# First convolution tap moved from ScalarE to VectorE, and a quantizing tail moved back in ScalarE's order

## The chip, the cores and the metric

The kernel runs on the 8 cores of one Trainium2 chip. Each core handles one of the 8 sequences (2048 tokens of 1024 channels) and all cores run the same program with the same weights. The metric is the device time in microseconds of the slowest core.

## The reference

One layer with an attention part and a feed-forward part, both fed by the same layer-normed input, and both added to x.

```python
xn = _layernorm(x, axis=-1)
x = x + attn(xn, wq, wk, wv, wo ...) + ffn(xn, w1, conv_w, conv_b, w2)

# attn: q, k, v = xn @ w.T + b, 16 heads of 64; softmax(q k^T / 8) v; @ wo.T + b

def bit_linear(x, w):        # act_quant: rows to 127 levels by their largest |x|
    xq = act_quant(x)        # weight_quant: weights to -1, 0, 1 times mean |w|
    wq = weight_quant(w)
    return einsum('bsd,hd->bsh', xq, wq)

h = bit_linear(xn, w1)                      # 1024 -> 4096
h = depthwise_conv1d(h, conv_w, conv_b)     # 3 taps along the sequence
h = silu(h)
y = bit_linear(h, w2)                       # 4096 -> 1024
```

## The kernel before

Everything is written out by hand: one function per engine and stage, and semaphores between them. Each engine works through its instructions in the order of the text. The stages are:

- **Stage 1** (`p1_*`, 16 tiles of 128 tokens): SyncE loads a tile of x (L169). VectorE computes the mean (L276 to L286), the reciprocal root and the normed tile (L288 to L300), its largest value and the scaled tile (L310 to L322), and copies transposed tiles out of PSUM (`evac`, L266). ScalarE does the sum of squares (L235), the square root (L244), and the rounding and rescaling of the quantized tile (`quant_tail`, L215 and L221). In the same stage ScalarE sums |w| over 64 chunks of w1 and w2 of 512 KB each, four chunks per tile: `wabs` (L206), after each of which it issues the load of the chunk two further on (`wdma`, L199). So two chunk loads are in flight at a time.
- **Stage 2 and 3** (`p23_*`): the q, k and v projections, scores, exp and context, with the quantizing of the weights between them. Then the output projection (`p35_*`).
- **Stage 4** (`p4_*`): the feed-forward part, in 4 blocks (`tb`) of 512 tokens. In a block TensorE makes 32 tiles of 128 hidden channels (`mm1_block`, L873, with two more columns at L878 for the right edge). The tile goes to one of two PSUM slots of `psA`; the slot may be filled again when the convolution of the tile two before is done (the wait at L871 on `p4cv`). Its weights come through a ring of two buffers, loaded by GpSimd (L1117) after the fill that used the buffer last.

The convolution of a tile takes three steps, each over 512 columns of the tile shifted by one: ScalarE writes `u_sb` = tap 0 times the tile (`op1_one`, L783), VectorE adds tap 1 (L1064) and tap 2 (L1069) in `conv_one`. ScalarE then applies silu (L794) into `h_act`. While VectorE convolves block `tb`, it also scales the tiles of block `tb - 1` (`quant_one`, L1080), which ScalarE rounds in two steps (L805, L810). After the seventh tile, and then after each fourth, VectorE takes the maximum of |h| over four more tiles into the running one (`amax_piece`, L1045 and L1049; the first of a block is L1041 alone). At the end of a block the maxima are turned into scales (`chain_block` on TensorE, `chain_v_block` on VectorE), and TensorE runs the second product of the block before (`mm2_block`, L920), for which half of the weights are loaded by ScalarE's queue (L834), behind its last silu of the block. The last block's second product stands alone (`mm2_block_last`, L942).

Of the kernel before, what the change touches and what calls it, by code (L numbers as in the profile page):

```python
# [17 lines left out]
NJC = DF // 128  # L18
# [15 lines left out]
def _build():  # L34
# [29 lines left out]
    def inc(name, by=1):  # L64
        sem(name); cnt[name] += by
        return cnt[name]
# [125 lines left out]
    def p1_scalar(s):  # L192
        NW = W1CH + W2CH

        def wdma(ch):
            if ch >= 2:
                s.wait_ge(sem("wabs"), ch - 1)
            src = w1_src(ch) if ch < W1CH else w2_src(ch - W1CH)
            s.dma_start(out=wf[:, (ch % 3) * 1024:(ch % 3 + 1) * 1024],  # L199
                        in_=src).then_inc(sem(f"wl{ch % 3}"), 16)  # L200
            inc(f"wl{ch % 3}", 16)

        def wabs(ch):
            acc = wsum1[:, ch:ch + 1] if ch < W1CH else wsum2[:, ch - W1CH:ch - W1CH + 1]
            s.wait_ge(sem(f"wl{ch % 3}"), 16 * (ch // 3 + 1))
            s.activation(out=wf[:, (ch % 3) * 1024:(ch % 3 + 1) * 1024],  # L206
                         in_=wf[:, (ch % 3) * 1024:(ch % 3 + 1) * 1024],
                         func=AF.Abs, accum_out=acc).then_inc(sem("wabs"), 1)
            inc("wabs")

        def quant_tail(i2):
            b2 = i2 % 2
            xnt2 = xn_t[:, b2 * 1024:(b2 + 1) * 1024]
            s.wait_ge(sem("p1q1"), i2 + 1)
            s.activation(out=xnt2, in_=xnt2, func=AF.Identity,  # L215
                         bias=meffneg[:, 0:1]).then_inc(sem("p1rt"), 1)
            inc("p1rt")
            s.wait_ge(sem("p1rt"), val("p1rt"))
            if i2 >= 2:
                s.wait_ge(sem("p1tpm"), 2 * i2 - 2)  # L220
            s.activation(out=xqb_t[:, b2 * 1024:(b2 + 1) * 1024], in_=xnt2,  # L221
                         func=AF.Identity,
                         scale=invsx[:, i2:i2 + 1]).then_inc(sem("p1xq"), 1)
            inc("p1xq")

        wdma(0); wdma(1)
        s.wait_ge(sem("p0v"), MEFF)
        for i in range(NT):
            b = i % 2
            if i >= 1:  # L230
                quant_tail(i - 1)
            s.wait_ge(sem(f"xl{b}"), 16 * (i // 2 + 1))
            if i >= 1:
                s.wait_ge(sem("p1sq"), i)
            s.activation(out=psA[:, 0:1024], in_=x_t[:, b * 1024:(b + 1) * 1024],  # L235
                         func=AF.Square,
                         accum_out=stt[:, b * 16 + 0:b * 16 + 1]).then_inc(sem("p1sq"), 1)
            inc("p1sq")
            for ch in (4 * i, 4 * i + 1):
                wabs(ch)  # L240
                if ch + 2 < NW:
                    wdma(ch + 2)
            s.wait_ge(sem("p1v"), 16 * i + 5)
            s.activation(out=stt[:, b * 16 + 3:b * 16 + 4],  # L244
                         in_=stt[:, b * 16 + 2:b * 16 + 3],
                         func=AF.Sqrt).then_inc(sem("p1sqrt"), 1)
            inc("p1sqrt")
            for ch in (4 * i + 2, 4 * i + 3):
                wabs(ch)
                if ch + 2 < NW:  # L250
                    wdma(ch + 2)
        quant_tail(NT - 1)
# [518 lines left out]
    def p4_scalar(s):  # L771
        s.wait_ge(sem("wqst0"), WQST0)
        s.wait_ge(sem("wqst1"), WQST1)

        def op1_one(tb, jc):
            r = tb * NJC + jc
            pslot = jc % 2
            ub = r % 3
            ps = psA[:, pslot * 1024:pslot * 1024 + 514]
            s.wait_ge(sem("p4m1"), r + 1)  # L780
            if r >= 3:
                s.wait_ge(sem("p4si"), r - 2)
            s.activation(out=u_sb[:, ub * 512:(ub + 1) * 512], in_=ps[:, 0:512],  # L783
                         func=AF.Identity, scale=cws[:, jc * 3 + 0:jc * 3 + 1],
                         bias=0.0).then_inc(sem("p4c1"), 1)
            inc("p4c1")

        def silu_one(tb, jc):
            r = tb * NJC + jc
            ub = r % 3  # L790
            s.wait_ge(sem("p4cv"), 2 * r + 2)
            if tb >= 1:
                s.wait_ge(sem("p4q"), (tb - 1) * NJC + jc + 1)
            s.activation(out=h_v[:, jc, 0:512],  # L794
                         in_=u_sb[:, ub * 512:(ub + 1) * 512],
                         func=AF.Silu, bias=cbc[:, jc:jc + 1]).then_inc(sem("p4si"), 1)
            inc("p4si")

        def round_one(tb, jc):
            r = tb * NJC + jc  # L800
            qs = r % 2
            s.wait_ge(sem("p4qa"), r + 1)
            if r >= 1:
                s.wait_ge(sem("p4q"), r)
            s.activation(out=qscr2[:],  # L805
                         in_=qscr[:, qs * 512:(qs + 1) * 512],
                         func=AF.Identity, bias=meff[:, 0:1]).then_inc(sem("p4qb"), 1)
            inc("p4qb")
            s.wait_ge(sem("p4qb"), val("p4qb"))
            s.activation(out=hq_v[:, jc, 0:512],  # L810
                         in_=qscr2[:],
                         func=AF.Identity, bias=meffneg[:, 0:1]).then_inc(sem("p4q"), 1)
            inc("p4q")

        def silu_block(tb):
            for jc in range(NJC):
                op1_one(tb, jc)
                if jc >= 2:
                    silu_one(tb, jc - 2)
                if tb >= 1:  # L820
                    round_one(tb - 1, jc)
            silu_one(tb, NJC - 2)
            silu_one(tb, NJC - 1)

        def w2q_block(tb):
            for co in range(2):
                for jc in range(NJC):
                    rr = (tb * 2 + co) * NJC + jc
                    b2 = rr % 4
                    if b2 >= 2:  # L830
                        continue
                    if rr >= 4:
                        s.wait_ge(sem("p4m2c"), rr - 3)
                    s.dma_start(out=w2q_sb[:, b2 * 512:(b2 + 1) * 512],  # L834
                                in_=w2q_d[jc * 128:(jc + 1) * 128,
                                          co * 512:(co + 1) * 512]).then_inc(
                                    sem(f"p4w2l{b2}"), 16)
                    inc(f"p4w2l{b2}", 16)

        silu_block(0)  # L840
        for tb in range(1, NTB):
            silu_block(tb)
            w2q_block(tb - 1)
        for jc in range(NJC):
            round_one(NTB - 1, jc)
            for co in range(2):
                idx = 2 * jc + co
                b2 = idx % 4
                if b2 >= 2:
                    continue  # L850
                s.wait_ge(sem("p4m2c"), 192 + idx - 3)
                s.dma_start(out=w2q_sb[:, b2 * 512:(b2 + 1) * 512],
                            in_=w2q_d[jc * 128:(jc + 1) * 128,
                                      co * 512:(co + 1) * 512]).then_inc(
                                sem(f"p4w2l{b2}"), 16)
                inc(f"p4w2l{b2}", 16)
    on("scalar", p4_scalar)

    def p4_tensor(t):
# [3 lines left out]
        def mm1_block(tb, jc0, jc1):  # L863
            for jc in range(jc0, jc1):
# [3 lines left out]
                ps = psA[:, pslot * 1024:pslot * 1024 + 514]  # L868
                t.wait_ge(sem(f"p4w1l{b}"), 16 * (r // 2 + 1))
                if r >= 2:  # L870
                    t.wait_ge(sem("p4cv"), 2 * (r - 1))  # L871
                for cc in range(NCH):
                    t.matmul(ps[:, 0:512],  # L873
                             w1q_sb[:, b * 1024 + cc * 128:b * 1024 + (cc + 1) * 128],
# [7 lines left out]
                mm.then_inc(sem("p4m1"), 1)  # L882
                inc("p4m1")

        def chain_block(tb):
            t.wait_ge(sem("p4sh"), 8 * tb + 1)
            for j in range(4):
                ao = AMX_OFF[j]
# [1 line left out]
                                 amax1[:, j * 128:(j + 1) * 128], identf[:])  # L890
            mm.then_inc(sem("p4sh"), 1)
            inc("p4sh")
            t.wait_ge(sem("p4sh"), 8 * tb + 4)
            for j in range(4):
                ao = AMX_OFF[j]
# [1 line left out]
                                 sh_cols[:, tb * 4 + j:tb * 4 + j + 1], identf[:])  # L897
            mm.then_inc(sem("p4sh"), 1)
            inc("p4sh")
            t.wait_ge(sem("p4sh"), 8 * tb + 6)  # L900
            for j in range(4):
                ao = AMX_OFF[j]
# [23 lines left out]

        def mm2_block_last(tb):
            t.wait_ge(sem("p4sh"), 8 * tb + 8)
            t.wait_ge(sem("p4cv"), 2 * (tb + 1) * NJC)
            t.wait_ge(sem("p4fin"), tb * 2 * 4)  # L930
            for jc in range(NJC):
                t.wait_ge(sem("p4q"), tb * NJC + jc + 1)
# [16 lines left out]
        mm1_block(0, 0, NJC)  # L949
        for tb in range(1, NTB):  # L950
            mm1_block(tb, 0, 2)
            chain_block(tb - 1)
            mm1_block(tb, 2, NJC)
            mm2_block(tb - 1)
        chain_block(NTB - 1)
        mm2_block_last(NTB - 1)
    on("tensor", p4_tensor)

    def p4_vec(v):
# [97 lines left out]
        def conv_one(tb, jc):  # L1057
# [2 lines left out]
            ub = r % 3  # L1060
            ps = psA[:, pslot * 1024:pslot * 1024 + 514]
            v.wait_ge(sem("p4m1"), r + 1)
            v.wait_ge(sem("p4c1"), r + 1)
            v.scalar_tensor_tensor(u_sb[:, ub * 512:(ub + 1) * 512],  # L1064
                                   ps[:, 1:513], cws[:, jc * 3 + 1:jc * 3 + 2],
                                   u_sb[:, ub * 512:(ub + 1) * 512],
# [178 lines left out]
```

## Time and profile before

| what | us |
|---|---|
| median of 2 runs | 2327.49 (2312.63 and 2342.36) |
| the profiled execution's own time | 2318.18 |
| its span, slowest core (core 4) | 2316.6 |
| spans of the 8 cores | 2297.0 to 2316.6 |
| stage 1, from the start to about | 229 |
| stages 2 and 3 | 230 to 1341 |
| output projection | 1341 to 1439 |
| stage 4 | 1439 to 2316 |

The span is the time from the first to the last instruction of a core. What lies around it is 2318.18 - 2316.6 = 1.6 us. No engine is busy for the whole span: TensorE 65%, ScalarE 50%, VectorE 41%. These are averages over stages, so each stage is read by itself. Durations in a row are those of one instruction; where two rows of one engine stand next to each other, the distance of their starts is what an instruction costs there with the semaphore between them.

### The profile page before, as it was taken

To read this page: it belongs to the slowest core of one execution; us is meant where nothing else is said; L and a number is where in the kernel's file an instruction comes from. 1 tells how busy PE (TensorE), PEld (TensorE's weight loads), DVE (VectorE), ACT (ScalarE), POOL (GpSimd) and SP (SyncE) were. 2 spreads that over 40 slices of the span, in tenths; PEclk is the share of its full clock that TensorE was granted. 3 is DMA by queue.
4 is the path that set the end of the run, shared out by engine and by line. 5 is a ranking of instruction groups with operands and counts; after the bars stand their busy time and mean duration, and the time that the engine had idled before them with its cause. 6 is when DMAs were issued, how large, how long until landed. Compare 5 with 4: busy or idle time off the path is not lost.

```text
span 2316.6 us, 24746 instructions; the slowest of 8 cores (2297.0 to 2316.6 us)
## 1 busy us (share of the span) xinstructions
PE 1497.4 (65%) x6986; PEld 556.8 (24%) x6986; DVE 944.1 (41%) x1360; ACT 1154.4 (50%) x1363; POOL 101.3 (4%) x193
## 2 busy tenths in 40 slices
PE   0111677777777777776776489656666657666766
PEld 0111222222222222222111123323222322322222
DVE  4565213233233233323222212677832781486033
ACT  4555047666667766667667400436610660265034
POOL 0000000000000000000000000111100110011000
PEclk9999879888899898989977789988887888888878
DMA  6665312221212111111111110222233224322434
GB/s 175 188 198 168 73 23 64 55 55 51 64 55 60 55 51 60 55 51 51 55 46 55 31 33 10 78 87 60 67 114 107 69 78 137 100 69 82 136 114 141
DMA packets 117956, 186.35 MB, mean 80 GB/s; under 512 B 44482, under 2 KB 77379, under 8 KB 117828
## 3 DMA queue, kind: packets, MB, share of 16 engines
q10 hardware_dynamic: 36864, 83.90, 11.9%
q0 software_dynamic: 16864, 50.35, 8.6%
q1 hardware_dynamic: 64100, 50.52, 7.3%
q8 instruction: 65, 1.06, 0.2%
q14 instruction: 63, 0.52, 0.1%
HBM read 167.95 MB, written 25.17 MB: 83 GB/s over the span
## 4 chain that ended last, share of the span: by engine, by line
PE 42%; ACT 19%; DVE 15%; issue 12%; DMA 10%; ACTq 1%; DVEq 1%; SPq 0%; POOL 0%; POOLq 0%
ACT probs L622 10%; PE psA L873 6%; PE psD L517 5%; PE psC L920 5%; PE psC L553 5%; PE psA L588 4%; DVE amax L1045 4%; DMA wf<-w_t 3%; DMA w2q_sb<-w2q_stage 3%; PE psC L557 3%; PE psA L731 3%; PE psD L529 3%; PE psC L567 2%; ACT wf L403 2%; DVE u_sb L1064 2%
## 5 line engine op out<-in xcount | busy, mean ns | idle before, releaser
L622 ACT ACTIVATE probs<-psA,bias_exp 128x1024 bf16<-128x1024 f32 x512 | 555.5, 1110 | 312.7 <-PE psA L591 306.4
L873 PE MATMUL psA<-xqT,w1q_sb 128*128 128x512 bf16 x1024 | 293.9, 438 | 157.0 <-DVE u_sb L1069 93.3
L553 PE MATMUL psC<-probs,vroll 128*65 128x512 bf16 x512 | 214.2, 418 | 166.4 <-ACT probs L622 158.7
L783 ACT ACTIVATE u_sb<-psA,cws 128x512 f32<-128x512 f32 x128 | 87.1, 681 | 267.4 <-PE psA L878 267.2
L920 PE MATMUL psC<-w2q_sb,hq 128*128 128x512 bf16 x576 | 168.9, 405 | 73.7 <-DMA w2q_sb<-w2q_stage 43.7
L591 PE MATMUL psA<-qroll,kroll 64*128 64x512 bf16 x512 | 214.9, 420 | 0.0
L588 PE MATMUL psA<-qroll,kroll 64*128 64x512 bf16 x512 | 214.8, 420 | 0.0
L557 PE MATMUL psC<-probs,vroll 128*65 128x512 bf16 x512 | 210.3, 411 | 0.0
L805 ACT ACTIVATE qscr<-qscr,meff 128x512 f32<-128x512 f32 x128 | 91.5, 715 | 229.6 <-DVE qscr L1080 215.4
L873 PEld LDWEIGHTS psA<-xqT,w1q_sb 128*128 128x128 bf16 x1024 | 101.1, 107 | 286.8 <-issue 218.7
L517 PE MATMUL psD<-xnT,wblk 128*128 128x512 bf16 x512 | 149.1, 422 | 11.1 <-DVE qroll L658 4.5
L652 DVE CAST vroll<-psD 128x256 bf16<-128x256 f32 x64 | 27.3, 427 | 262.2 <-PE psD L536 262.2
L1064 DVE SCALAR_TENSOR_TENSOR u_sb<-psA,cws,u_sb 128x512 f32<-128x512 f32 x128 | 95.8, 748 | 90.5 <-ACT u_sb L783 90.4
L553 PEld LDWEIGHTS psC<-probs,vroll 128*65 128x65 bf16 x512 | 57.0, 111 | 312.5 <-issue 312.5
L185 PE MATMUL psB<-identb_s,xqb_t 128*128 128x128 bf16 x128 | 16.2, 307 | 165.5 <-DVE xnT L266 165.5
L567 PE MATMUL psC<-denrow,onesr_s 1*64 1x512 f32 x64 | 55.4, 962 | 96.9 <-DVE denrow L692 96.9
L1014 DVE TENSOR_TENSOR out_t<-xr_t,y_attn 128x512 f32<-128x512 f32 x32 | 22.0, 688 | 228.6 <-PE psD L920 201.5
L666 DVE RECIPROCAL rtile<-psC 128x512 f32<-128x512 f32 x32 | 107.2, 3349 | 8.6 <-PE psC L569 8.6
L1045 DVE TENSOR_REDUCE amax<-h_act 128x512 f32<-128x2048 f32 x28 | 103.0, 3680 | 5.7 <-ACT h_act L794 5.7
L1080 DVE TENSOR_TENSOR qscr<-h_act,shb_sb 128x512 f32<-128x512 f32 x128 | 87.4, 684 | 39.1 <-ACT qscr L805 38.4
L529 PE MATMUL psD<-wvq,xnT 128*128 128x256 bf16 x512 | 92.9, 321 | 13.3 <-DVE vroll L652 12.2
L1069 DVE SCALAR_TENSOR_TENSOR u_sb<-psA,cws,u_sb 128x512 f32<-128x512 f32 x128 | 96.0, 750 | 13.3
(139 smaller groups left out, 1915.3 us busy)
## 6 DMA issues: line engine op xcount, KB each, us to landing
wf<-w_t ACTq DMA_DIRECT2D x128, 512.0 KB, 4.0
w1q_sb<-w1q_stage POOLq DMA_DIRECT2D x128, 256.0 KB, 2.9
w2q_sb<-w2q_stage SPq DMA_DIRECT2D x128, 128.0 KB, 2.2
w2q_sb<-w2q_stage ACTq DMA_DIRECT2D x128, 128.0 KB, 2.2
x_t<-x SPq DMA_DIRECT2D x16, 512.0 KB, 6.7
w1q_stage<-wqb SPq DMA_DIRECT2D x32, 256.0 KB, 2.6
w2q_stage<-wqb SPq DMA_DIRECT2D x32, 256.0 KB, 2.0
xr_t<-x POOLq DMA_DIRECT2D x32, 256.0 KB, 4.1
```

Source lines behind the costliest of these rows:

```text
L517: mm = t.matmul(psD[:, 0:512], wblk[:, off + cc * 128:off + (cc + 1) * 128], xnTv[:, cc, b * 512:(b + 1) * 512], start=(cc == 0), stop=(cc ...
L529: t.matmul(psD[:, 0:256], xnTv[:, cc, ti * 128:(ti + 1) * 128], wvq[:, (qv % 2) * 2048 + cc * 256:(qv % 2) * 2048 + (cc + 1) * 256], start ...
L553: t.matmul(psC[0:65, 0:512], v_v[:, qvj % 2, kcj, laj, 0:65], probs[:, pslot * 1024:pslot * 1024 + 512], start=(kcj == 0), stop=(kcj == NT ...
L557: mm = t.matmul(psC[0:65, 512:1024], v_v[:, qvj % 2, kcj, laj + 1, 0:65], probs[:, pslot * 1024 + 512:pslot * 1024 + 1024], start=(kcj == ...
L588: t.matmul(sA, kTv[0:64, hp % 2, kc * 128:(kc + 1) * 128], qTv[0:64, hp % 2, qb * 512:(qb + 1) * 512], start=True, stop=True, tile_positio ...
L591: mm = t.matmul(sB, kTv[64:128, hp % 2, kc * 128:(kc + 1) * 128], qTv[64:128, hp % 2, qb * 512:(qb + 1) * 512], start=True, stop=True, til ...
L622: s.activation(out=probs[:, pslot * 1024:(pslot + 1) * 1024], in_=psA[:, pp * 1024:(pp + 1) * 1024], func=AF.Exp, scale=0.125, bias=bias_e ...
L666: v.reciprocal(rtile[:], psC[:, 1024:1536]).then_inc(sem("p3nv"), 1); inc("p3nv")
L873: t.matmul(ps[:, 0:512], w1q_sb[:, b * 1024 + cc * 128:b * 1024 + (cc + 1) * 128], xqTv[:, cc, tb * 512:tb * 512 + 512], start=(cc == 0), ...
L920: mm = t.matmul(psm2, hq_v[:, jc, tt * 128:(tt + 1) * 128], w2q_sb[:, b2 * 512:(b2 + 1) * 512], start=(jc == 0), stop=(jc == NJC - 1))
L1045: v.reduce_max(amax2[:], hT[:, :, 4 * k:4 * k + 4], axis=AX, apply_absolute_value=True).then_inc(sem("p4fo"), 1)
L1064: v.scalar_tensor_tensor(u_sb[:, ub * 512:(ub + 1) * 512], ps[:, 1:513], cws[:, jc * 3 + 1:jc * 3 + 2], u_sb[:, ub * 512:(ub + 1) * 512], ...
```

## The change

Three things are edited.

1. `quant_tail(i - 1)` in stage 1 moves from the start of ScalarE's tile `i` to behind its first two weight chunks, ahead of the square root.
2. Tap 0 of the convolution moves from ScalarE (`op1_one`, gone) to VectorE, as a `tensor_scalar` at the head of `conv_one`, followed by a wait for its own result. It takes over the wait for the third silu before (`p4si`). `p4cv` now counts three steps for a tile, and all waits on it are scaled.
3. `chain_block` on TensorE is split into three functions that are called one behind the other; the order of instructions there stays.

```diff
@@ p1_scalar
         for i in range(NT):
             b = i % 2
-            if i >= 1:
-                quant_tail(i - 1)
             s.wait_ge(sem(f"xl{b}"), 16 * (i // 2 + 1))
...
                 if ch + 2 < NW:
                     wdma(ch + 2)
+            if i >= 1:
+                quant_tail(i - 1)
             s.wait_ge(sem("p1v"), 16 * i + 5)
@@ p4_scalar
-        def op1_one(tb, jc):
...
-            s.wait_ge(sem("p4m1"), r + 1)
-            if r >= 3:
-                s.wait_ge(sem("p4si"), r - 2)
-            s.activation(out=u_sb[:, ub * 512:(ub + 1) * 512], in_=ps[:, 0:512],
-                         func=AF.Identity, scale=cws[:, jc * 3 + 0:jc * 3 + 1],
-                         bias=0.0).then_inc(sem("p4c1"), 1)
-            inc("p4c1")
...
-            s.wait_ge(sem("p4cv"), 2 * r + 2)
+            s.wait_ge(sem("p4cv"), 3 * r + 3)
...
-                op1_one(tb, jc)
@@ p4_tensor
-                    t.wait_ge(sem("p4cv"), 2 * (r - 1))
+                    t.wait_ge(sem("p4cv"), 3 * (r - 1))
@@ conv_one
             v.wait_ge(sem("p4m1"), r + 1)
-            v.wait_ge(sem("p4c1"), r + 1)
+            if r >= 3:
+                v.wait_ge(sem("p4si"), r - 2)
+            v.tensor_scalar(u_sb[:, ub * 512:(ub + 1) * 512], ps[:, 0:512],
+                            cws[:, jc * 3 + 0:jc * 3 + 1], None,
+                            OP.mult).then_inc(sem("p4cv"), 1); inc("p4cv")
+            v.wait_ge(sem("p4cv"), val("p4cv"))
```

How ScalarE's program stands in stage 1, from the square root of tile 0 to that of tile 1. L244 is the root, L206 the sum of a weight chunk, L199 the load of a later one, L215 and L221 the tail, L235 the sum of squares. Before:

```order
L244 ACTIVATE stt<-stt 128x1
L206 ACTIVATE wf,wsum<-wf 128x1024
L199 DMA wf<-w_t 128x1024
L206 ACTIVATE wf,wsum<-wf 128x1024
L199 DMA wf<-w_t 128x1024
L215 ACTIVATE xn_t<-xn_t,meffneg 128x1024
L221 ACTIVATE xqb_t<-xn_t,invsx 128x1024
L235 ACTIVATE psA,stt<-x_t 128x1024
L206 ACTIVATE wf,wsum<-wf 128x1024
L199 DMA wf<-w_t 128x1024
```

With the change (L233 is now the sum of squares):

```order
L244 ACTIVATE stt<-stt 128x1
L206 ACTIVATE wf,wsum<-wf 128x1024
L199 DMA wf<-w_t 128x1024
L206 ACTIVATE wf,wsum<-wf 128x1024
L199 DMA wf<-w_t 128x1024
L233 ACTIVATE psA,stt<-x_t 128x1024
L206 ACTIVATE wf,wsum<-wf 128x1024
L199 DMA wf<-w_t 128x1024
L206 ACTIVATE wf,wsum<-wf 128x1024
L199 DMA wf<-w_t 128x1024
L215 ACTIVATE xn_t<-xn_t,meffneg 128x1024
L221 ACTIVATE xqb_t<-xn_t,invsx 128x1024
```

The two instructions of the tail now have two chunk sums and two load issues more ahead of them, and the square root directly behind them.

How VectorE's program stands in stage 4, at two tiles of a block behind the first one. Before (L1080 scales a tile of the block before, L1064 and L1069 are taps 1 and 2):

```order
L1080 TENSOR_TENSOR qscr<-h_act,shb_sb 128x512
L1064 SCALAR_TENSOR_TENSOR u_sb<-psA,cws,u_sb 128x512
L1069 SCALAR_TENSOR_TENSOR u_sb<-psA,cws,u_sb 128x512
L1080 TENSOR_TENSOR qscr<-h_act,shb_sb 128x512
L1064 SCALAR_TENSOR_TENSOR u_sb<-psA,cws,u_sb 128x512
```

With the change (the same three are now L1079, L1063 and L1068, and L1059 is tap 0):

```order
L1079 TENSOR_TENSOR qscr<-h_act,shb_sb 128x512
L1059 TENSOR_SCALAR u_sb<-psA,cws 128x512
L1063 SCALAR_TENSOR_TENSOR u_sb<-psA,cws,u_sb 128x512
L1068 SCALAR_TENSOR_TENSOR u_sb<-psA,cws,u_sb 128x512
L1079 TENSOR_TENSOR qscr<-h_act,shb_sb 128x512
L1059 TENSOR_SCALAR u_sb<-psA,cws 128x512
```

One instruction per tile has come in on VectorE, 128 in all, and as many have gone from ScalarE. The maxima (L1045, L1049) stand where they stood, behind the seventh tile and each fourth after it.

## Rows read from the trace of the kernel before

**Rows 1.** First line; two stretches: busy PE, PEld, DVE, ACT, POOL, PEclk, DMA share, GB/s.
```profile
span 2316.6 us, 24746 instructions; the slowest of 8 cores (2297.0 to 2316.6 us)
...
0.00:229.00 229.00, 29.82 (x237) 22.96 (x238) 125.60 (x341) 128.95 (x208) 0.82 (x5) 1.00 0.64 184
1439.00:2316.00 877.00, 575.15 (x3136) 251.60 (x3136) 468.79 (x620) 339.56 (x513) 84.62 (x158) 0.84 0.32 96
```

**Rows 2.** Timeline of ScalarE, one tile of stage 1 (start us, us, engine line op).
```profile
126.25 0.33 ACTq L199 DMA_DIRECT2D wf<-w_t  x1
...
128.35 0.20 ACT L244 ACTIVATE stt<-stt 128x1 f32<-128x1 f32 x1 [0.51 <-ACT wf L206]
129.62 1.06 ACT L206 ACTIVATE wf<-wf 128x1024 f32<-128x1024 f32 x1 [1.06 <-DMA wf<-w_t]
...
134.82 1.15 ACT L215 ACTIVATE xn_t<-xn_t,meffneg 128x1024 f32<-128x1024 f32 x1 [1.33 <-DVE xn_t L322]
...
138.21 1.04 ACT L206 ACTIVATE wf<-wf 128x1024 f32<-128x1024 f32 x1
...
141.52 0.20 ACT L244 ACTIVATE stt<-stt 128x1 f32<-128x1 f32 x1 [0.51 <-ACT wf L206]
```

**Rows 3.** Line L199 alone, 126 to 131.5 us: three chunk loads, issue to landing.
```profile
L199 ACTq DMA_DIRECT2D wf<-w_t x3: 334/334/362, 126.3 to 130.8; - x3
...
DMA to landing us min/median/max: 3.3/4.3/6.7
```

**Rows 4.** Line L244 alone: the 16 square roots of stage 1.
```profile
L244 ACT ACTIVATE stt<-stt x16: 202/203/203, 17.5 to 221.0; 128x1 f32<-128x1 f32 x16
```

**Rows 5.** Timeline of VectorE in stage 1, from one square root towards the next.
```profile
100.58 0.16 DVE L288 RECIPROCAL stt<-stt 128x1 f32<-128x1 f32 x1 [2.36 <-ACT stt L244]
...
111.58 0.15 DVE L286 TENSOR_SCALAR stt<-stt 128x1 f32<-128x1 f32 x1
```

**Rows 6.** Timeline of VectorE and TensorE in stage 4, block 1, four tiles.
```profile
1619.93 3.68 DVE L1045 TENSOR_REDUCE amax<-h_act 128x512 f32<-128x2048 f32 x1
...
1624.33 0.68 DVE L1080 TENSOR_TENSOR qscr<-h_act,shb_sb 128x512 f32<-128x512 f32 x1
1624.93 0.74 DVE L1064 SCALAR_TENSOR_TENSOR u_sb<-psA,cws,u_sb 128x512 f32<-128x512 f32 x1
...
1625.78 0.75 DVE L1069 SCALAR_TENSOR_TENSOR u_sb<-psA,cws,u_sb 128x512 f32<-128x512 f32 x1
...
1626.67 3.44 PE L873 MATMUL psA<-xqT,w1q_sb 128*128 128x512 bf16 x8 [3.57 <-DVE u_sb L1069]
...
1630.16 1.92 PE L873 MATMUL psA<-xqT,w1q_sb 128*128 128x512 bf16 x8
1630.45 0.69 ACT L783 ACTIVATE u_sb<-psA,cws 128x512 f32<-128x512 f32 x1 [1.15 <-PE psA L878]
...
1631.24 0.75 DVE L1064 SCALAR_TENSOR_TENSOR u_sb<-psA,cws,u_sb 128x512 f32<-128x512 f32 x1 [1.67 <-ACT u_sb L783]
```

**Rows 7.** Timeline, maxima that mark periods: two of block 0, one of block 1.
```profile
1474.51 3.68 DVE L1045 TENSOR_REDUCE amax<-h_act 128x512 f32<-128x2048 f32 x1
...
1546.41 3.67 DVE L1045 TENSOR_REDUCE amax<-h_act 128x512 f32<-128x2048 f32 x1
...
1682.07 3.65 DVE L1045 TENSOR_REDUCE amax<-h_act 128x512 f32<-128x2048 f32 x1
```

**Rows 8.** The nearest operation to the new one (line L658), and the page's group L1064.
```profile
L658 DVE TENSOR_SCALAR qroll<-psD,bqc x32: 749/750/752, 243.5 to 1122.9; 128x512 bf16<-128x512 f32 x32
...
L1064 DVE SCALAR_TENSOR_TENSOR u_sb<-psA,cws,u_sb 128x512 f32<-128x512 f32 x128 | 95.8, 748 | 90.5 <-ACT u_sb L783 90.4
```

**Rows 9.** Timeline, end of block 1: last tap, second product's first matmuls.
```profile
1687.88 0.75 DVE L1069 SCALAR_TENSOR_TENSOR u_sb<-psA,cws,u_sb 128x512 f32<-128x512 f32 x1
...
1691.48 1.44 PE L920 MATMUL psC<-w2q_sb,hq 128*128 128x512 bf16 x3 [8.67 <-DMA w2q_sb<-w2q_stage]
```

**Rows 10.** The page's DMA issues: KB each, median us from issue to landing.
```profile
w1q_sb<-w1q_stage POOLq DMA_DIRECT2D x128, 256.0 KB, 2.9
```

More of the change, by code:

```diff
@@ L773, in p4_scalar @@
         s.wait_ge(sem("wqst1"), WQST1)
-        def op1_one(tb, jc):
[L776 to L779, printed above, removed]
-            s.wait_ge(sem("p4m1"), r + 1)
-            if r >= 3:
-                s.wait_ge(sem("p4si"), r - 2)
-            s.activation(out=u_sb[:, ub * 512:(ub + 1) * 512], in_=ps[:, 0:512],
-                         func=AF.Identity, scale=cws[:, jc * 3 + 0:jc * 3 + 1],
-                         bias=0.0).then_inc(sem("p4c1"), 1)
-            inc("p4c1")
         def silu_one(tb, jc):
@@ L883, in mm1_block, with chain_s1 @@
                 inc("p4m1")
-        def chain_block(tb):
+        def chain_s1(tb):
             t.wait_ge(sem("p4sh"), 8 * tb + 1)
@@ L892, in chain_block, with chain_s2 @@
             inc("p4sh")
+        def chain_s2(tb):
             t.wait_ge(sem("p4sh"), 8 * tb + 4)
@@ L899, in chain_block, with chain_s3 @@
             inc("p4sh")
+        def chain_s3(tb):
             t.wait_ge(sem("p4sh"), 8 * tb + 6)
@@ L928, in mm2_block_last @@
             t.wait_ge(sem("p4sh"), 8 * tb + 8)
-            t.wait_ge(sem("p4cv"), 2 * (tb + 1) * NJC)
+            t.wait_ge(sem("p4cv"), 3 * (tb + 1) * NJC)
             t.wait_ge(sem("p4fin"), tb * 2 * 4)
@@ L951, in p4_tensor @@
             mm1_block(tb, 0, 2)
-            chain_block(tb - 1)
+            chain_s1(tb - 1)
+            chain_s2(tb - 1)
+            chain_s3(tb - 1)
             mm1_block(tb, 2, NJC)
             mm2_block(tb - 1)
-        chain_block(NTB - 1)
+        chain_s1(NTB - 1)
+        chain_s2(NTB - 1)
+        chain_s3(NTB - 1)
         mm2_block_last(NTB - 1)
```

## The prediction

> **What bounds the kernel now.** I read the page first, then busy time by stage, then the timelines of one tile of stage 1 and of one group of four tiles in stage 4. The change touches only these two stages: 229 and 877 of 2316.6 us [rows 1]. In neither is an engine busy throughout. In stage 1 the DMA share is 0.64 and ScalarE works 129 of 229 us; in stage 4 TensorE works 575 and VectorE 469 of 877. So both are bound by loops of waits, and I price the loops.
>
> Stage 1. The 16 square roots start from 17.5 to 221.0 us, one per 13.57 us [rows 4]. The tile shown takes 141.52 - 128.35 = 13.17 [rows 2]. There two waits alternate on ScalarE. After the square root it waits for a weight chunk (1.06 us), and before the tail it waits for VectorE's L322 (1.33 us): from root to tail 134.82 - 128.35 = 6.47 us are VectorE's chain. The chunk loads are the second loop. A load issued at 126.25 lands in 3.3 us and is summed at 129.62. The load issued behind that, some 1.2 us later, takes 6.7 us, as the 512 KB of x go over beside it [rows 3], and is summed at 138.21, 7.4 us after its issue, 0.7 more than it needed.
>
> Stage 4, blocks 1 to 3. A period is four tiles and one maximum. From 1619.93 to 1682.07 there are four periods of 15.54 us [rows 6, 7]. A maximum holds VectorE for 1624.33 - 1619.93 = 4.40 us. Meanwhile TensorE fills both slots, then stands still. It starts again at 1626.67, when VectorE has convolved one tile. This fill shows 3.44 us for eight matmuls, the next one 1.92, so the first runs at TensorE's lower level, after a stand of 3.57 us [rows 6]. VectorE catches up and waits 1.67 us for it. In block 0, without the scaling of the block before, five periods take 1546.41 - 1474.51, so 14.38 us each [rows 7].
>
> **The change part by part.** *The new instruction.* The trace has its like: L658 is a `tensor_scalar` of 128x512 f32 out of PSUM with a scale per partition, and takes 750 ns [rows 8]. Its result goes into the next step, so its cost is a start-to-start distance as from L1064 to L1069, which are as long: 1625.78 - 1624.93 = 0.85 us [rows 6]. Over 128 tiles that is 109 us of VectorE, the end of the range if nothing hid it. On the other side the row of L1064 has 90.4 us of waiting for ScalarE's tap 0 [rows 8], which is no longer waited for by name. If all of it went, 109 - 90 = 19 us were left. Neither end is right, since most of these waits are for TensorE's fill behind tap 0 and stay.
>
> A page differs here. The Trainium skill, "VectorE: DVE Perf Modes", the section on the TRN2 errata, gives 120 + 512 cycles at 0.96 GHz, 658 ns, for such an operation out of PSUM, and 172 + 512 cycles at 1.2 GHz, 570 ns, for the one on ScalarE that is removed. By it the move also goes to the dearer engine. The row says 750 ns, and the sum goes by the row; by the page it would be 0.09 x 128 = 12 us smaller.
>
> *A period in blocks 1 to 3.* The steps of a tile on VectorE are scaling 0.60 (1624.33 to 1624.93), the new tap 0 at 0.85, tap 1 at 0.85, and tap 2 at 0.66 to the next one's start. That last number is the 0.75 of its duration less the overlap with the next start, as between 1624.33 and 1624.93, where 0.68 shows as 0.60. A tile is 2.96, four are 11.84, and with the maximum the floor is 16.24 us. Now the waits, from the start of the maximum. The first tile's last tap ends at 4.40 + 0.60 + 0.85 + 0.85 + 0.75 = 7.45. TensorE starts 0.14 later (1625.78 + 0.75 against 1626.67), at 7.59. The fill at the lower level can be read after 1630.45 - 1626.67 = 3.78, at 11.37. VectorE, through with the second tile and the third scaling, is there at 4.40 + 2 x 2.96 + 0.60 = 10.92, so it waits 0.45. The fourth tile's fill starts at about 11.1, takes 2.3, and is there before VectorE wants it at 14.3. A period is 16.24 + 0.45 = 16.69, which is 1.15 more than 15.54. A block has six of them: 6.9 us.
>
> *The ends of these blocks.* At the head the first two results of tap 0 were made on ScalarE beside the scale chain; now the first costs 0.85 before TensorE may refill. The tiles before the first maximum go at the pace of fills and weight loads, which I cost at nothing further. At the foot the last tap ends 0.85 later. That is on the path: the weight loads of the second product stand behind ScalarE's silu of that tile (L1069 from 1687.88, first matmul at 1691.48, released by the landing of w2q_sb) [rows 9]. So a block is 6.9 + 0.85 + 0.85 = 8.6, and three are 26.
>
> *Block 0.* The fill at the lower level again starts 0.85 later. From its end on nothing changes, as VectorE's tap 0 takes the place of ScalarE's (1630.45 to 1631.24 is 0.79, against 0.85). That is 0.9 in each of six periods and 0.85 at the foot: 6 us. Stage 4: 26 + 6 = 32 us.
>
> *What ScalarE gains in stage 4.* 128 x 0.69 us go from it, but its silu and rounding wait for VectorE. I cost it at nothing. The split of `chain_block` moves nothing.
>
> *The tail in stage 1.* The wait for VectorE before the tail goes. The tail is now in the first chunk wait. The loop of loads decides. Counted from the issue at 126.25: 2.10 to the place of the root, 2.35 for the tail (L215 takes 1.15, L221 as long), root and gap 0.65, so the chunk starts at 5.1 and not at 3.4, with its 3.3 long landed. The next load is issued 1.25 later; it lands after L and takes 1.25 to the next issue. A tile is 5.1 + 1.25 + L + 1.25 = 7.6 + L. With L = 4.3, the other load in the rows, it is 11.9; with 6.7 it is 14.3 [rows 3]. VectorE's own floor, from 100.58 to 111.58 with the last step and the root behind it, is 11.4 [rows 5]. Against 13.57 over 15 tiles that is -25 to +11 us. The x load is issued behind L300, which follows the root as before, so it again meets this load, which is in the queue a little earlier. I take L = 6.0, so 13.6: no gain. The time that the tail covers in one place is what it uncovered in the other.
>
> *Sum.* 2318.18 + 32 + 0 = 2350 us, 1.4% above the profiled execution and 1.0% above the median of the two runs, 2327.49.
>
> **The rivals.**
>
> *Stage 1 speeds up.* VectorE's chain leaves ScalarE's loop, and if the loads spread, L is 4.3. For it: the DMA share of 0.64 leaves room. Against it: the load beside x took 6.7. It gives -25: 2325 us.
>
> *VectorE was only waiting.* All 90 us of waits for tap 0 go, and stage 4 pays 19: 2337 us. For it: the row is plain. Against it: the wait of 1.67 at 1631.24 stands behind TensorE's fill, with ScalarE itself idle 1.15 before [rows 6].
>
> *TensorE stays at its lower level, and the kernel is slower by over 2%.* This is one mechanism: as VectorE sets the pace at 2.96 us a tile, TensorE, which works about 2.2 of them (the 1.92 and the two-column matmuls), stands before each fill, and if that is enough to hold the lower level, a fill takes 3.78 each time. The fourth tile's fill then ends at 11.1 + 3.8 = 14.9 against 14.3, 0.55 in 18 periods: 10 us. In the seven tiles before each first maximum the ring of weights takes 2.9 [rows 10] + 3.8 = 6.7 for two tiles, 3.35 against 2.96: 8 us in three blocks. Block 0 adds 1.5 in six periods, where the fourth fill is waited for in full, and 4 at its start: 13. Together 31: 2381 us. It decides from the point at which the stand of about 0.8 us before a fill is enough. Against it: the mean granted clock in stage 4 is 0.84 [rows 1], and the fill at the low level is one that follows a stand of 3.57.
>
> *The change does nothing.* If ScalarE's tap 0 had been late everywhere, its loss would be hidden and the time 2318. The floor of 16.24 over 15.54 speaks against it, at the least 13 us in 18 periods.
>
> **How the numbers follow.** The forecast gets 0.52, stage 1 faster 0.18, only waiting 0.12, the lower level 0.13, nothing 0.05. The range reaches from 2322, the side of the first rival and just below it, to 2382, the lower level's price. From no change a measurement of this kernel can tell about 2%, or 46 us. Slower by more takes the lower level, or the forecast with stage 1 at its +11 and a little more: 0.16. Faster by more than 2% needs all of stage 1's gain and none of stage 4's cost: 0.03. The rest, 0.81, lies within.
>
> **What would show it.** In the changed profile the new instruction should take 750 ns, 128 times, and VectorE's busy time rise by some 96 us. The maxima in blocks 1 to 3 should start 16.7 us apart, and in block 0 15.3. The wait in front of a tap 0 should stand on TensorE, about 0.5 us once in four. Stage 4 should be 32 us longer. In stage 1 no wait on L322 should be left, the chunk waits should be longer, and the roots 13.6 apart. Roots under 12.5 apart would make the first step of stage 1 wrong; periods under 16.2 would make the floor wrong; fills of 3.4 us on most tiles would mean the lower level.

## The result, and the profile after

The changed kernel takes 2355.16 us (median of 11 runs, lowest 2344.4). The kernel before, on the same chips, takes 2312.56 (median of 10 runs, lowest 2306.6). The ratio is 1.0195, 95% interval 1.017 to 1.0221: slower by about 45 us. The forecast was 2350 us.

Ratios and comparisons leave out the runs that lie over 1.5% above the fastest of their kernel (four of the kernel before, one of the changed one); without them the kernel before stands at about 2311 us, under the 2327 of the two runs shown ahead of the prediction and under the 2318 of its profiled execution. The profiled execution of the changed kernel took 2344.4 us and is its fastest, so the two spans understate the loss. Therefore I read stages as means over the 8 cores. Stage 1 is read up to the first matmul of the weight means, stage 4 from the first L873 (now L859) to the core's end:

| mean of 8 cores, us | stage 1 | stages 2 and 3 | output projection | stage 4 |
|---|---|---|---|---|
| before | 235.2 | 1104.1 | 97.0 | 868.5 |
| changed | 230.3 | 1103.4 | 95.8 | 908.5 |
| difference | -4.9 | -0.7 | -1.2 | +40.0 |

So the loss is in stage 4, and it is larger than the 32 us of the forecast. Stage 1 gives a little. The differences add up to 33 us, and the measured loss is 45. The profiled execution is low for the changed kernel in its means too: its cores take 2338.1 us in the mean, where the kernel's runs average 2343.9, and its slowest core lies 4.7 us above that mean, where it is 10.7 in an average run. So some 12 us of the loss stand in no column of this table. How far a stage differs between two profiled executions is seen where the program of the stage is the same: stage 1 in six kernels that have it as before (233.5 to 236.3), stage 4 in four (865.3 to 870.0).

The head of the page after, and the groups of the new instruction and of the fills (the row of L1064 before is in [rows 8]):

```profile
span 2342.8 us, 24519 instructions; the slowest of 8 cores (2332.1 to 2342.8 us)
...
PE 1485.7 (63%) x6887; PEld 558.2 (24%) x6986; DVE 1035.3 (44%) x1488; ACT 1084.4 (46%) x1235; POOL 101.7 (4%) x193
...
L859 PE MATMUL psA<-xqT,w1q_sb 128*128 128x512 bf16 x984 | 294.6, 446 | 195.4 <-DVE u_sb L1068 125.5
...
L1059 DVE TENSOR_SCALAR u_sb<-psA,cws 128x512 f32<-128x512 f32 x128 | 95.6, 747 | 26.1 <-PE psA L864 25.8
```

Tap 0 takes 747 ns on VectorE, as the row of L658 said. VectorE is busy for some 91 us more than the 944 before. In front of its first tap it waits 26.1 us, where it waited 90.5 before. In return TensorE waits 125.5 us for the last tap, where the same group waited 93.3 before, in a trace of another core. The wait changed engines.

The group of four tiles that answers to [rows 6], on the slowest core of the changed kernel (L1039 is the maximum, L1079 the scaling, L1059, L1063 and L1068 the taps, L859 the fill):

```profile
1623.32 3.66 DVE L1039 TENSOR_REDUCE amax<-h_act 128x512 f32<-128x2048 f32 x1
...
1628.30 0.75 DVE L1059 TENSOR_SCALAR u_sb<-psA,cws 128x512 f32<-128x512 f32 x1
...
1630.90 3.57 PE L859 MATMUL psA<-xqT,w1q_sb 128*128 128x512 bf16 x8 [5.28 <-DVE u_sb L1068]
1631.27 0.74 DVE L1059 TENSOR_SCALAR u_sb<-psA,cws 128x512 f32<-128x512 f32 x1
...
1634.84 0.75 DVE L1059 TENSOR_SCALAR u_sb<-psA,cws 128x512 f32<-128x512 f32 x1 [0.52 <-PE psA L864]
...
1637.81 0.75 DVE L1059 TENSOR_SCALAR u_sb<-psA,cws 128x512 f32<-128x512 f32 x1
...
1640.18 3.65 DVE L1039 TENSOR_REDUCE amax<-h_act 128x512 f32<-128x2048 f32 x1
```

The two maxima are 16.86 us apart. From the first maximum to the fill are 7.58 us (7.59 was forecast; in [rows 6] it is 6.74), and TensorE has stood 5.28 us. The fill shows 3.57 us, VectorE has caught up and waits 0.52 for it (0.45 was forecast), and the fourth tile's tap finds its fill done. The forecast built this period from rows as 16.69; over all cores in blocks 1 to 3 such periods take 16.84 us (15.43 before). The first of the six distances in a block is another kind: its maximum (L1041, now L1035) has no joining step (L1049, now L1043) behind it. It takes 15.87 us (13.98 before). The mean of all six is 16.68 (15.19 before).

### The profile page after: what moved, and what is told of

Same layout as the page of the kernel before. It is cut to its first block, busy times and chain, and to the rows that moved or that the text cites. A ratio compares the mean times of both kernels' runs of the same rounds, so it can differ in the third digit from the quotient of the medians.

```text
span 2342.8 us, 24519 instructions; the slowest of 8 cores (2332.1 to 2342.8 us)
## 1 busy us (share of the span) xinstructions
PE 1485.7 (63%) x6887; PEld 558.2 (24%) x6986; DVE 1035.3 (44%) x1488; ACT 1084.4 (46%) x1235; POOL 101.7 (4%) x193
## 3 DMA queue, kind: packets, MB, share of 16 engines
q10 hardware_dynamic: 36864, 83.90, 11.4%
## 4 chain that ended last, share of the span: by engine, by line
PE 40%; DVE 18%; ACT 17%; issue 12%; DMA 10%; ACTq 1%; DVEq 1%; SPq 0%; POOL 0%; POOLq 0%
ACT probs L622 10%; PE psA L859 5%; PE psC L910 5%; PE psC L553 5%; DMA wf<-w_t 5%; PE psD L517 5%; PE psA L588 4%; DVE amax L1039 4%; PE psC L557 3%; DMA w2q_sb<-w2q_stage 3%; PE psD L529 3%; DVE u_sb L1063 3%; PE psA L731 3%; DVE u_sb L1059 2%; PE psC L567 2%
## 5 line engine op out<-in xcount | busy, mean ns | idle before, releaser
L859 PE MATMUL psA<-xqT,w1q_sb 128*128 128x512 bf16 x984 | 294.6, 446 | 195.4 <-DVE u_sb L1068 125.5
L859 PEld LDWEIGHTS psA<-xqT,w1q_sb 128*128 128x128 bf16 x1024 | 102.4, 108 | 324.9 <-issue 260.1
L517 PE MATMUL psD<-xnT,wblk 128*128 128x512 bf16 x480 | 139.2, 412 | 15.1 <-DVE qroll L658 4.5
L781 ACT ACTIVATE h_act<-u_sb,cbc 128x512 f32<-128x512 f32 x128 | 91.2, 712 | 94.4 <-DVE u_sb L1068 94.4
L1059 DVE TENSOR_SCALAR u_sb<-psA,cws 128x512 f32<-128x512 f32 x128 | 95.6, 747 | 26.1 <-PE psA L864 25.8
L1079 DVE TENSOR_TENSOR qscr<-h_act,shb_sb 128x512 f32<-128x512 f32 x128 | 87.6, 685 | 38.3 <-ACT qscr L792 37.7
L1039 DVE TENSOR_REDUCE amax<-h_act 128x512 f32<-128x2048 f32 x28 | 102.3, 3655 | 4.1 <-ACT h_act L781 4.1
L1068 DVE SCALAR_TENSOR_TENSOR u_sb<-psA,cws,u_sb 128x512 f32<-128x512 f32 x128 | 96.1, 751 | 13.7 <-DVE u_sb L1063 0.5
```

What stands on the lines that cost most here:

```text
L517: mm = t.matmul(psD[:, 0:512], wblk[:, off + cc * 128:off + (cc + 1) * 128], xnTv[:, cc, b * 512:(b + 1) * 512], start=(cc == 0), stop=(cc ...
L859: t.matmul(ps[:, 0:512], w1q_sb[:, b * 1024 + cc * 128:b * 1024 + (cc + 1) * 128], xqTv[:, cc, tb * 512:tb * 512 + 512], start=(cc == 0), ...
L1039: v.reduce_max(amax2[:], hT[:, :, 4 * k:4 * k + 4], axis=AX, apply_absolute_value=True).then_inc(sem("p4fo"), 1)
L1059: v.tensor_scalar(u_sb[:, ub * 512:(ub + 1) * 512], ps[:, 0:512], cws[:, jc * 3 + 0:jc * 3 + 1], None, OP.mult).then_inc(sem("p4cv"), 1); ...
```

## The experiments

All stage times below are means of 8 cores, as above; "period" is the mean distance of the maxima from the first to the seventh of a block, over 8 cores, so that the shorter first one is in it; "root" is the mean distance of the 16 square roots of stage 1. Before: period 15.19 in blocks 1 to 3, 14.00 in block 0, root 13.60. Changed: 16.68, 15.37, root 13.32.

**e1, only the tail of stage 1.** The edit is the first hunk of the change on the kernel before:

```diff
-            if i >= 1:
-                quant_tail(i - 1)
...
+            if i >= 1:
+                quant_tail(i - 1)
             s.wait_ge(sem("p1v"), 16 * i + 5)
```

> The kernel before with only the tail of stage 1 moved; tap 0 stays on ScalarE. Theory (the two edits act in their own stages and add up): stage 1, up to the first matmul of the weight means, falls from 235 us (mean of the 8 cores before) to about 230, as in the changed kernel; stage 4 stays at 868; the time is 5 us shorter than before, ratio 0.998. Rival (the loop of chunk loads was loosened and only the profiled execution hides it): the time falls by 10 us or more, with square roots under 13 us apart. Second rival: nothing, stage 1 within 2 us of before.

Measured: ratio 0.9992 (0.9971 to 1.0013), no difference that can be told in the time. Stage 1 is 232.1 us (-3.1), root 13.39, stage 4 865.3. The 3 us are not much more than the spread of stage 1 between executions, but 232.1 and the changed kernel's 230.3 both lie under all six values of the old order. The wait on L322 before the tail is gone, but for the last tile's. On core 0, in the first 200 us, ScalarE's wait for chunks is 55.3 us (on core 0 of the kernel before it is 53.0):

```profile
ACT wf L206 <- DMA wf<-w_t: 55.3, 34, 4.7
```

The theory holds within what the stage shows; neither rival does.

**e2, only tap 0.** The changed kernel with the tail put back, so e1's hunk reversed.

> The changed kernel with the tail of stage 1 put back; tap 0 on VectorE. Theory: stage 4 at 908 us as in the changed kernel (868 before), stage 1 at 235, time 40 to 46 us above before, ratio 1.017 to 1.020, so a few us slower than the changed kernel. Periods of 16.9 us between the maxima in blocks 1 to 3. Rival (part of the loss comes from stage 1's move, through a later phase of the loads): time at or under that of the changed kernel.

Measured: ratio 1.0173 (1.0148 to 1.0199), 2356.7 us. Stage 4 is 908.2, stage 1 234.6, period 16.69 (16.82 without the first one of a block, where 16.9 was expected). Stage 4 is that of the changed kernel within 0.3 us, so the two edits act each in its stage; tap 0 alone is the loss. Whether the tail takes anything off it can't be told from the time: e2 was expected to be a few us slower than the change, its ratio is the lower one, and the two intervals overlap.

**e3 and e4, which of the taps cost.** Both put a choice into the kernel before (waits on `p4cv` count two or three steps accordingly):

```diff
-                op1_one(tb, jc)
+                if on_act(jc):
+                    op1_one(tb, jc)
...
-            v.wait_ge(sem("p4c1"), r + 1)
+            if on_act(jc):
+                v.wait_ge(sem("p4c1"), C1S[r])
+            else:
+                v.tensor_scalar(...)      # tap 0 as in the change
```

In e3 `on_act(jc)` is true for tiles 0, 7, 11, 15, 19, 23, 27, 31 of a block; in e4 it is true for all others.

> Tail as before. ScalarE keeps tap 0 of 8 of the 32 tiles of a block: tile 0 and the first tile behind each maximum (7, 11, ... 31); VectorE makes the other 24. Theory (the refill of the slot behind a maximum starts 0.85 us later for each tap 0 that VectorE makes before it, and most of the other taps fall into time in which VectorE waited for TensorE): a period is 15.8 to 16.0 us against 15.5 before and 16.9 with all on VectorE; stage 4 is 868 + 14 = 882 us. Rival (every tap 0 on VectorE costs alike): 24 of 32 of the 40 us, 898 us.

> The counterpart: VectorE makes tap 0 of tile 0 and of the first tile behind each maximum only, 8 of 32; ScalarE makes the other 24. Tail as before. Theory: each of these 32 instructions delays the refill by 0.85 us, and nothing hides it: period 16.3 to 16.4 us, stage 4 at 868 + 26 = 894 us, so 8 instructions a block cost more than the 24 of the other run. Rival (each costs alike): a quarter of 40 us, 878 us.

Measured: e3, with 24 of 32 taps on VectorE, has ratio 1.0102 (1.0071 to 1.0132), stage 4 at 884.4 us, 15.9 over before, period 15.77. e4, with 8 of 32, has ratio 1.012 (1.0094 to 1.0145), stage 4 at 896.4, 27.9 over before, period 16.34. The first and the seventh maximum of block 1 in e3, on its slowest core:

```profile
1597.18 3.67 DVE L1052 TENSOR_REDUCE amax<-h_act 128x512 f32<-128x2048 f32 x1
...
1692.24 3.63 DVE L1056 TENSOR_REDUCE amax<-h_act 128x512 f32<-128x2048 f32 x1
```

and the same two in e4:

```profile
1591.60 3.68 DVE L1052 TENSOR_REDUCE amax<-h_act 128x512 f32<-128x2048 f32 x1
...
1689.85 3.63 DVE L1056 TENSOR_REDUCE amax<-h_act 128x512 f32<-128x2048 f32 x1
```

That is 95.06 / 6 = 15.84 and 98.25 / 6 = 16.38 us. The rival, by which each tap costs alike, wanted 898 and 878. In stage 4, 8 instructions a block (one behind each maximum and one at the head) cost 28 us, or 0.87 us for each of the 32. The other 96 cost 16 us, or 0.17 each. Place decides, not number. Without the first of each block the periods are 15.95 and 16.56 us; 15.8 to 16.0 and 16.3 to 16.4 were expected. The two losses add up to 43.8 us, 3.8 more than all 128 together, so the prices are not quite independent.

**e5 and e6, what bounds stage 1.** Both let one more chunk load fly, over four buffers instead of three; e6 also has the tail moved:

```diff
-            if ch >= 2:
-                s.wait_ge(sem("wabs"), ch - 1)
+            if ch >= 3:
+                s.wait_ge(sem("wabs"), ch - 2)
...
-                if ch + 2 < NW:
-                    wdma(ch + 2)
+                if ch + 3 < NW:
+                    wdma(ch + 3)
```

> The kernel before, tail in its old place, with one more chunk load of |w| in flight (three, over four buffers). Theory (two loops bound stage 1 at about the same pace: the loads, and VectorE's chain from square root to tail): with the loads loosened the chain still gives 6.5 + 2.35 + 1.05 + 3.3 = 13.2 us a tile; stage 1 is 229 to 232 us against 235. Rival (only the loads bind): tiles under 12.5 us, stage 1 under 220 us.

> The same with the tail moved as in the change; tap 0 on ScalarE. Theory: each of the two edits removes one loop, and only both together show: a tile comes down to VectorE's floor of 11.4 us or to the pace of the bytes (2.6 MB at the 236 GB/s seen in the busy part of a tile, 11.1 us), so 11.4 to 12, stage 1 at 205 to 212 us, time 25 us below before, ratio 0.989. Rival (the DMA engines are the bound of stage 1 at their mean rate of 190 GB/s): 13 us a tile or more, under 8 us gained.

Measured: e5 has ratio 0.9999 (0.9979 to 1.0019), stage 1 at 230.2, root 13.19. e6 has ratio 0.9873 (0.9847 to 0.9899), stage 1 at 203.8 us (205 to 212 was expected), root 11.42, so its rival of 13 us a tile falls. The tail alone gave 3 us, the ring alone 5, both together 31. The rows of the tail (L215) in e5 and of the root (L244) in e6, with what each waited for (us, times), name the loop that is left:

```profile
L215 ACT ACTIVATE xn_t<-xn_t,meffneg x16: 1147/1148/1149, 25.9 to 224.2; 128x1024 f32<-128x1024 f32 x16
...
  DVE xn_t L322: 51.3, 16
```

```profile
L244 ACT ACTIVATE stt<-stt x16: 186/203/203, 19.1 to 190.5; 128x1 f32<-128x1 f32 x16
...
  DVE stt L286: 11.2, 13
```

In e5 the loads bind little: on core 0, in the first 200 us, ScalarE waits 14.0 us for chunks (53.0 before) and 44.2 us for VectorE's L322. In e6 that wait is off the loop, and ScalarE waits for L286: VectorE's own steps are the floor, at the 11.4 us read from [rows 5].

**e7 and e8, TensorE's level.** Matmuls that nobody reads go behind the fill of tiles 8, 12, ... 28, in e7 into the kernel before (10 in block 0, 14 in the others), in e8 into the changed one (16 and 20):

```diff
                 mm.then_inc(sem("p4m1"), 1)
                 inc("p4m1")
+                if jc >= 8 and jc % 4 == 0:
+                    for _ in range(10 if tb == 0 else 14):
+                        t.matmul(psC[:, 0:512], xqTv[:, 0, 0:128],
+                                 xqTv[:, 1, 0:512], start=True, stop=True)
```

> The kernel before, with matmuls that nobody reads put into TensorE's stand behind the fill of tiles 8, 12, ... 28 (10 of 128x128x512 in block 0, 14 in the others, into psC); the outputs don't depend on them. Theory (the fill behind a maximum takes 3.8 us because TensorE stood and its granted clock fell to the lower level): with the stand filled it takes 2.1 to 2.3; the period falls from 15.2 to about 13.6 us in blocks 1 to 3 and from 14.0 to 12.4 in block 0; stage 4 is 868 - 38 = 830 us, ratio 0.984. Rival (the level is set by load over a longer time, or the fill waits for its weights): no gain, and the extra matmuls that overlap cost up to 10 us.

> The changed kernel with the same filling (16 matmuls in block 0, 20 in the others, as the stands are longer). Theory (VectorE's own steps are the floor in blocks 1 to 3, 16.24 us, and the lower level costs only the 0.5 us behind it; in block 0 the floor is 13.84 against 15.4 measured): stage 4 falls from 908 to about 891, so filling gives back 17 us here and 38 before, and the price of tap 0 on VectorE grows from 40 to about 60 us. Rival (it was the level that made the change dear): stage 4 comes to within 10 us of the filled kernel before.

Measured: e7 has ratio 0.9888 (0.9865 to 0.991), stage 4 at 840.8 us, 27.7 below before, period 14.10 and 12.64 in block 0. e8 has ratio 1.0143 (1.0118 to 1.0167) against before, stage 4 at 893.8, 14.7 below the change, period 16.20 and 14.06. Between e7 and e8 stage 4 differs by 53 us, where the kernels without filling differ by 40. A period of e8, TensorE and VectorE:

```profile
1626.11 1.89 PE L859 MATMUL psA<-xqT,w1q_sb 128*128 128x512 bf16 x8 [0.91 <-DVE u_sb L1072]
...
1628.85 3.70 DVE L1043 TENSOR_REDUCE amax<-h_act 128x512 f32<-128x2048 f32 x1
...
1631.00 4.48 PE L872 MATMUL psC<-xqT 128*128 128x512 bf16 x20
...
1633.86 0.75 DVE L1063 TENSOR_SCALAR u_sb<-psA,cws 128x512 f32<-128x512 f32 x1
...
1636.46 1.89 PE L859 MATMUL psA<-xqT,w1q_sb 128*128 128x512 bf16 x8 [0.98 <-DVE u_sb L1072]
1636.83 0.74 DVE L1063 TENSOR_SCALAR u_sb<-psA,cws 128x512 f32<-128x512 f32 x1
```

The fill behind the maximum now shows 1.89 us and not 3.57. The granted clock (the column behind POOL's) in that fill is 1.00 of full speed. In the changed kernel, in the end of the stand and the first 2.1 us of the slow fill shown above, it is 0.50. The two stretches, e8 first:

```profile
1636.50:1638.30 1.80, 1.80 (x13) 0.84 (x14) 1.70 (x3) 1.14 (x2) 0.00 (x0) 1.00 0.00 0
```

```profile
1629.00:1633.00 4.00, 2.10 (x6) 0.74 (x7) 3.58 (x7) 3.00 (x6) 0.00 (x0) 0.50 0.00 0
```

Tap 0 follows tap 0 at 2.97, and none waits. This is the floor by itself: periods behind the first take 16.31 us in blocks 1 to 3, and the forecast had 16.24. TensorE also stands 0.9 us before each fill, which takes 1.89 all the same. So the rival of the lower level, whose condition was that a stand of some 0.8 us is enough to hold it, is refuted. The changed kernel itself says so too: over its 8 cores, in blocks 1 to 3, the fills of the first two tiles behind a maximum take 1.89 us at the median, and only the third, behind a stand of 5.11 at the median, takes 3.57 (the fourth follows it at once and takes 2.06).

e7 fell short of its 38 us. TensorE's waits for the weights of its fills did not grow: they are 53.5 us on e7's slowest core and 55.4 on that of the kernel before. What VectorE waits for between two maxima is tap 0 from ScalarE, and ScalarE has no idle time there:

```profile
1633.76 0.67 ACT L783 ACTIVATE u_sb<-psA,cws 128x512 f32<-128x512 f32 x1
...
1636.37 0.67 ACT L783 ACTIVATE u_sb<-psA,cws 128x512 f32<-128x512 f32 x1
1637.14 0.75 DVE L1068 SCALAR_TENSOR_TENSOR u_sb<-psA,cws,u_sb 128x512 f32<-128x512 f32 x1 [0.41 <-ACT u_sb L783]
```

Tap 0, silu and the two rounding steps of a tile take ScalarE 1636.37 - 1633.76 = 2.61 us, where VectorE needs 0.60 + 0.85 + 0.66 = 2.11 for its scaling and two taps. Over all cores in blocks 1 to 3 VectorE waits for tap 0 at the second, third and fourth tile of each period, 0.25 to 0.44 us in the mean, and before the tap 0 of these tiles ScalarE's idle time is at most 0.01 us in the mean. So with the stand filled ScalarE's four instructions are the next bound of these blocks. No run was made to lift it.

**e9 and e10, a version that beats both.** e6 with e7's filling, and the same with 13 and 16 matmuls.

> What the runs so far point to, together: tap 0 stays on ScalarE, the tail moved as in the change, three chunk loads in flight, and TensorE's stand filled with 10 and 14 matmuls. Theory (the gains lie in different stages and add up): stage 1 at 204 us as in e6, stage 4 at 841 as in e7, time 28 + 26 = 54 us below before, 2258 us, ratio 0.977. Rival (power or DMA state carries over from stage to stage, or an earlier stage 4 meets slower cores): less than 45 us.

> The same with 13 matmuls in block 0 and 16 in the others. Theory (what counts is only that the stand is filled; the last 0.4 us of it don't matter, and beyond the stand each matmul of 0.22 us delays the fill): within 4 us of e9, faster or slower. Rival (a short stand left is enough to lower the clock for a part of the next fill): 8 us or more faster.

Measured: e9 takes 2255.9 us, ratio 0.9757 (0.9742 to 0.9772), stage 1 at 203.1, stage 4 at 839.3. The gains add up. e10 takes 2256.3 us, ratio 0.9771 (0.9748 to 0.9795), stage 4 at 842.4: within the 4 us of the theory. e9 is 55 us faster than the kernel before and 99 us faster than the changed one.

## Why the prediction was right, and where its steps were off

The forecast of 2350 us missed by 5. In blocks 1 to 3 of stage 4 the mechanism holds; in block 0 and in stage 1 a step of it was wrong, and that the total came so close is in part luck. Step by step:

- **Price of the instruction.** 0.85 us from start to start, from L658 and L1064. The group shows 747 ns, and a tile takes 2.97 us in e8, where the sum of its steps gave 2.96. By an estimate from the cycle formula in the Trainium skill ("VectorE: DVE Perf Modes", the TRN2 errata) it would have been 658 ns; this trace, with its 747, does not agree.
- **Period of blocks 1 to 3.** "A period is 16.24 + 0.45 = 16.69": measured 16.84, for periods with the joining step, which the forecast's 4.40 us for a maximum contain. e8 shows the 16.24 (16.31 measured), and its difference to the change, 0.53, the wait. That the mean of all six, 16.68, meets the forecast is chance.
- **What was subtracted from it, and how often.** "1.15 more than 15.54", "a block has six of them": this term was mis-sized. The 15.54 was a fair sample; all cores give 15.43. But only five of the six distances are of this kind, and they lengthen by 1.41. The first, without the joining step, goes from 13.98 to 15.87, so by 1.89. A block lengthens by 8.9 us and the three by 26.8 instead of 20.7. Why the first one pays more was not traced.
- **Block 0.** "From its end on nothing changes, as VectorE's tap 0 takes the place of ScalarE's": this step failed. It holds for the third tile of a period, not for the fourth. Before, ScalarE made tap 0 of the fourth tile while VectorE was at the third. Core 4 before, third and fourth tile's tap 1:

```profile
1485.04 0.75 DVE L1064 SCALAR_TENSOR_TENSOR u_sb<-psA,cws,u_sb 128x512 f32<-128x512 f32 x1 [3.03 <-ACT u_sb L783]
...
1486.97 0.75 DVE L1064 SCALAR_TENSOR_TENSOR u_sb<-psA,cws,u_sb 128x512 f32<-128x512 f32 x1 [0.32 <-ACT u_sb L783]
```

and after, third and fourth tile's tap 0:

```profile
1486.16 0.75 DVE L1059 TENSOR_SCALAR u_sb<-psA,cws 128x512 f32<-128x512 f32 x1 [1.72 <-PE psA L864]
...
1488.63 0.75 DVE L1059 TENSOR_SCALAR u_sb<-psA,cws 128x512 f32<-128x512 f32 x1
```

The distance is 1.93 before, the pace of a fill, and 2.47 after, the pace of VectorE's three steps. Over all cores and periods of the block it is 2.25 and 2.58, so 0.33 more, and the third tile's tap 1 comes 1.05 later behind the maximum, where 0.9 was forecast. Together that is the measured 1.37. Six periods give 8.2 us instead of 5.4. With the stands filled the difference is the same (14.06 against 12.64 is 1.42), so it isn't TensorE's level.

- **Heads and feet.** 40.0 - 26.8 - 8.2 leaves 5.0 us for three heads and four feet, forecast at 0.85 each, 6. Read by themselves, the three heads lengthen by 1.1 each and the feet of the first three blocks by 0.9; the foot of the last block does not lengthen (190.5 us against 191.4).
- **ScalarE's gain in stage 4.** Cost at nothing. No run shows it by itself: the prices of e3 and e4 have it in them. Behind a maximum there is no sign of one, as 0.85 us of VectorE's time cost 0.87.
- **Stage 1.** "A tile is 5.1 + 1.25 + L + 1.25 = 7.6 + L", with L taken as 6.0: this step named the wrong load. Its L is the load for the first chunk of a tile, issued behind the first sum after the root. In the changed kernel that one lands in 4.5 us, in the mean of all cores, and would let a tile pass in 12.1. The load issued behind it, for the second chunk, lands in 6.1, and its chunk waits for it in each of 104 tiles looked at. On core 0, issue, sum, and the issue of the same load one tile on:

```profile
128.53 0.34 ACTq L199 DMA_DIRECT2D wf<-w_t  x1
...
135.26 1.06 ACT L206 ACTIVATE wf<-wf 128x1024 f32<-128x1024 f32 x1 [3.88 <-DMA wf<-w_t]
...
142.25 0.33 ACTq L199 DMA_DIRECT2D wf<-w_t  x1
```

From the sum to the next issue are 6.99 us, and in them the tail stands with its 2.35 us. So a tile is about 7.1 + 6.1 = 13.2, and the roots are 13.32 apart. The forecast of 13.6 is near by luck, as its 6.0 fits the load behind the one that it named. In the stage that is -5 us in the change and -3 in e1, at forecast 0 and inside its -25 to +11. That the tail covers in one place what it uncovers in the other is shown by e5 and e6: take the loads out of the way and the same move is worth 26 us, 230.2 to 203.8.

- **Where the number started.** The sum began at the profiled 2318.18, some 7 us above the later level of before, 2311. Stage 4 was taken 8 us too short and stage 1 5 us too long, and some 12 us of the measured loss are in no stage of the profiled execution. These errors offset each other to 5 us, which is luck, and the forecast ratio of 1.014 fell short of the measured 1.0195 by more than its interval.

Of the rivals, "VectorE was only waiting" gave 19 us for stage 4 and fell: 64 of the 90 us of waits in front of VectorE's first tap went, but TensorE's waits grew. "Stage 1 speeds up" fell (e1): its load did land in about the 4.3 us that it wanted (4.5), but the one behind it bound the tile. "The change does nothing" fell (e2).

## What to carry to other kernels

Where two engines share work in a ring of two slots, price a moved instruction by its place in the period: the one ahead of the release of a slot, behind a long instruction that has let the other engine run dry, pays in full (0.87 us here, for a cost of 0.85 by itself), and those that fall into time in which the engine waits pay a fifth. Where two loops run at about the same pace, loosening one shows nothing (3 and 5 us), and an edit that seems worthless may be half of a pair worth 31. Before a period is multiplied, check that all of its kind are alike: here the first of a block is shorter by 1.45 us and paid 1.89 where the others paid 1.41.

## What had not been expected of the hardware

Matmuls without a use paid for themselves. Where TensorE had stood for 5.28 us, its granted clock was 0.50 of full speed, the level of 1.2 GHz, and the eight matmuls of the next fill took 3.57 us. With the stand filled the clock was 1.00, the level of 2.4 GHz, and they took 1.89. The kernel before gained 1.1% by this (e7), though TensorE executed 312 matmuls more (7298 against 6986). A stand of 0.9 us before each fill left the clock at its upper level (e8).
